# Values of two groups made in one stretch, with one group of scores made ahead

**Profile.** The page is one execution under the profiler, slowest core; times in us unless marked ns, Lnnn a source line. Parts: engine busy times, 40 slices in busy tenths (PEclk is TensorE's granted clock), DMA queues, the critical chain, the costliest instruction groups (busy, mean ns, idle before and its releaser), DMA issues.

```text
span 197.7 us, 4163 instructions
## 1 busy us (share of the span) xinstructions
PE 186.3 (94%) x1261; PEld 146.4 (74%) x1262; DVE 167.3 (85%) x495; ACT 136.1 (69%) x376; POOL 64.3 (33%) x159
## 2 busy tenths in 40 slices
PE   7998999899799999999999999999999999998970
PEld 2686789878678696968677696968778696967750
DVE  6799787887998888989797987989898888978684
ACT  2723540176898878979696978879798877978430
POOL 7380461210371226033421603161261205021242
PEclk9969999999999999999999999999999999999997
DMA  5849800000001192064109203710741282010003
GB/s 140 229 107 317 297 7 0 0 3 2 0 23 39 57 266 60 3 148 174 55 21 269 93 3 109 218 53 8 199 154 28 76 246 59 5 53 3 0 0 106
DMA packets 20243, 17.94 MB, mean 91 GB/s; under 512 B 5877, under 2 KB 16254, under 8 KB 20222
## 3 DMA queue, kind: packets, MB, share of 16 engines
q1 hardware_dynamic: 19422, 17.29, 30.0%
q10 hardware_dynamic: 800, 0.39, 0.7%
HBM read 16.93 MB, written 0.75 MB: 89 GB/s over the span
## 4 chain that ended last, share of the span: by engine, by line
PE 80%; DVE 8%; issue 3%; ACT 3%; DMA 2%; SPq 1%; POOL 1%; POOLq 1%; DVEq 0%; ACTq 0%
PE bank L912 61%; PE bank L1092 17%; DMA gate_sb<-L_cond_w_gate_dram 2%; DVE hidden L651 1%; ACT hidden L567 1%; DVE neg_s L802 1%; DVE score L675 1%; POOL x_sb L484 1%; ACT q_both L535 1%; DVE xn L854 1%; POOLq L61 1%; PE bank L1007 0%; DVE x_sb L864 0%; PE bank L1157 0%; PE bank L1031 0%
## 5 line engine op out<-in xcount | busy, mean ns | idle before, releaser
L567 ACT ACTIVATE hidden<-neg_s,neg_max 128x512 f32<-128x512 f32 (+3 forms) x128 | 70.9, 555 | 17.0 <-DVE neg_max L802 15.1
L802 DVE CUSTOM_DVE_ANT_0 neg_s<-bank,bias_sb,neg_null_now 128x512 f32<-128x512 f32 (+3 forms) x128 | 65.7, 546 | 12.9 <-PE bank L912 12.4
L1092 PE MATMUL bank<-ident,hidden 128*128 128x128 f32 x320 | 48.5, 275 | 0.1
L912 PE MATMUL bank<-k_hi,q_both 128*128 128x512 f32 (+3 forms) x128 | 45.4, 360 | 2.3 <-DVE q_both L739 1.1
L1092 PEld LDWEIGHTS bank<-ident,hidden 128*128 128x128 f32 x320 | 36.5, 141 | 2.6 <-issue 0.4
L912 PE MATMUL bank<-probsT,v_sb 128*64 128x256 f32 (+3 forms) x264 | 38.0, 431 | 0.0
L912 PE MATMUL bank<-k_lo,q_one 65*128 65x512 f32 (+3 forms) x128 | 37.5, 323 | 0.0
L912 PEld LDWEIGHTS bank<-k_hi,q_both 128*128 128x128 f32 x128 | 24.2, 189 | 10.4 <-issue 5.7
L264 ACT ACTIVATE probsT<-bank 128x512 f32<-128x512 f32 x40 | 23.6, 590 | 9.1 <-PE bank L1092 8.8
L912 PEld LDWEIGHTS bank<-probsT,v_sb 128*64 128x64 f32 x264 | 16.4, 136 | 17.2 <-issue 15.4
L266 DVE COPY probsT<-bank 128x512 f32<-128x512 f32 x40 | 27.5, 687 | 1.5 <-PE bank L1092 0.6
(11 more groups left out here) (148 smaller groups left out, 236.2 us busy)
## 6 DMA issues: line engine op xcount, KB each, us to landing
bias_sb<-fside_16xSxS_dram SPq DMA_DIRECT2D x8, 512.0 KB, 5.8
inv_wide<-inv_dram SPq DMA_DIRECT2D x28, 128.0 KB, 2.9
bias_sb<-fside_16xSxS_dram SPq DMA_DIRECT2D x8, 384.0 KB, 4.8
bias_sb<-fside_16xSxS_dram SPq DMA_DIRECT2D x8, 256.0 KB, 3.9
bias_sb<-fside_16xSxS_dram SPq DMA_DIRECT2D x8, 128.0 KB, 3.2
wq_sb<-L_cond_Wq_dram SPq DMA_DIRECT2D x1, 512.0 KB, 4.3
wo_sb<-L_cond_Wo_dram SPq DMA_DIRECT2D x1, 512.0 KB, 8.6
out_dram<-x_sb SPq DMA_DIRECT2D x3, 128.0 KB, 1.8
```

The lines of the kernel that those rows point to most:

```text
L567: nc.scalar.activation(probs[:, b, h, at_t[t]:at_t[t] + w], neg_s[:, (b + i) % 2, off:off + w], ACT.Exp, bias=neg_max[:, b, h * QT + t:h * ...
L802: nc.vector.tensor_tensor_reduce(out=neg_s[:, (b + i) % 2, off:off + w], in0=S_BANK[(b + i) % 2][:, off:off + w], in1=bias_sb[:, par, h, a ...
L912: return nc.tensor.matmul(o, a, b, start=start, stop=stop, skip_group_check=loose)
L1092: last = nc.tensor.transpose(T_BANK[(b + i) % 2][:, cols(c)], probs[:, b, h, at:at + P], ident[:])
```

**Timings so far.**

- median of 3 runs: 200.2 us
- lowest run: 199.26 us
- the profiled execution: its time / its span: 199.6 us / 197.7 us
- mean granted clock of TensorE: 0.986
- busy: TensorE (PE): 186.3 us, 94% of the span
- busy: VectorE (DVE): 167.3 us, 85%
- busy: ScalarE (ACT): 136.1 us, 69%
- busy: GpSimd (POOL): 64.3 us, 33%
- the chain that ended last: PE 80%, DVE 8%, issue 3%, ACT 3%

**Computes.**

```python
q = (xn @ Wq).reshape(b, n, H, DH).transpose(0, 2, 1, 3) * scale
k, v = ...                                # one head, a null key and value ahead
sim = jnp.einsum('bhid,bjd->bhij', q, k) + bias
sim = jnp.where(causal_mask, neg, sim)
sim = jnp.where(mask_p[:, None, None, :], sim, neg)
attn = jax.nn.softmax(sim, axis=-1)
out = jnp.einsum('bhij,bjd->bhid', attn, v)
out = out.transpose(0, 2, 1, 3).reshape(b, n, INNER) @ Wo
return layernorm(out, g_out)
```

**Change tried.** At the end of each second group (b = 1, slot 4) TensorE makes the values of the two groups before it, one after the other, the second group's into PV_BANK and the first group's into X_BANK; no values are made at the end of the first group. Ahead of that stretch it makes the scores of slot 0 of the next pair, and VectorE and ScalarE do their parts of that slot there too. The projections move one group later, the second group's normalisation to slot 4, and the transposes of that slot stand behind the values.

```diff
--- before.py
+++ after.py
@@ -171,6 +171,7 @@
         bank = [ctx.enter_context(nc.psum_tensor(f"bank{i}", [P, S], f32)) for i in range(8)]
         S_BANK, T_BANK, PV_BANK, X_BANK, F_BANK = bank[0:2], bank[2:4], bank[4], bank[5], bank[6:8]
         LAST_BANK = [PV_BANK, S_BANK[0]]
+        VALUES_BANK = [X_BANK, PV_BANK]
         GATE_BANK, UP_BANK, Y_BANK, W_BANK = bank[0:2], bank[2:4], bank[4:8], bank[6:8]
 
         ld = {n: sem("ld_" + n) for n in ("x", "x_second", "router", "gate", "up", "down", "sgate", "sup", "sdown",
@@ -234,6 +235,10 @@
 
             q, c = (p, 1) if b == 0 else (p + 1, 0)
             return (q, c) if q < PAIRS else None
+
+        def made_early(p, b, i):
+
+            return (b, i) == (0, 0) and 0 < p < PAIRS
 
         def ordinal(p, b):
             return B * p + b
@@ -597,8 +602,10 @@
                         done = lagged(p, b, i, LAG)
                         if done and (done[1] + done[2]) % 2 == 0:
                             evacuate(act, *done)
-                        if p < PAIRS:
+                        if p < PAIRS and not made_early(p, b, i):
                             exp_slot(p, b, i)
+                        if (b, i) == (1, SLOTS - 1) and p + 1 < PAIRS:
+                            exp_slot(p + 1, 0, 0)
                         if p < PAIRS and last and i == 0:
                             null_weight(*last)
 
@@ -831,7 +838,7 @@
                     dve.wait_ge(inv_in[b], 32 * p + 32)
                 else:
                     dve.wait_ge(wide_ok, b + 1)
-                nc.vector.tensor_tensor(headsT[:, half(b)], PV_BANK[:], inv_wide[:, b, :], ALU.mult).then_inc(head_ok, 1)
+                nc.vector.tensor_tensor(headsT[:, half(b)], VALUES_BANK[b][:], inv_wide[:, b, :], ALU.mult).then_inc(head_ok, 1)
 
             def last_stats(n, part):
 
@@ -870,10 +877,14 @@
                 for b in range(B):
                     for i in range(SLOTS):
                         one, two = back(p, b, 1), back(p, b, 2)
-                        if two and i == 1 and p < PAIRS:
+                        if two and (b, i) == (0, 1) and p < PAIRS:
                             normalise(*two)
-                        if p < PAIRS:
+                        if p < PAIRS and not made_early(p, b, i):
                             score_slot(p, b, i, par, j)
+                        if (b, i) == (1, SLOTS - 1) and p + 1 < PAIRS:
+                            score_slot(p + 1, 0, 0, 1 - par, j + par)
+                        if two and (b, i) == (1, SLOTS - 1) and p < PAIRS:
+                            normalise(*two)
                         if (p, b) == (0, 0):
                             if i == 0:
                                 tokens_lo(1, bank[3])
@@ -1102,12 +1113,17 @@
                 tiles_k, banks = PIECES[piece]
                 for i in banks:
                     evacuated(pe, p, b, i)
-                if piece == 0 and any_step(p, b, 1):
-                    pe.wait_ge(head_ok, n)
+                if piece == 0 and b == 1 and any_step(p, b, 2):
+                    pe.wait_ge(head_ok, n - 1)
+                if piece == 0 and b == 0:
+                    if p + 1 < PAIRS:
+                        pe.wait_ge(qlo_ok[0], 2 * p + 4)
+                    else:
+                        pe.wait_ge(wide_ok, 1)
                 for k in tiles_k:
                     w = (QT - k) * P
                     for h in range(2):
-                        last = mm(PV_BANK[h * D:(h + 1) * D, k * P:S], v_sb[:, b * QT + k, :],
+                        last = mm(VALUES_BANK[b][h * D:(h + 1) * D, k * P:S], v_sb[:, b * QT + k, :],
                                   probsT[:, b, h, at_j[k]:at_j[k] + w], k == 0, k == 2, loose=True)
                 last.then_inc(pv_ps, 1)
 
@@ -1187,12 +1203,22 @@
                 for b in range(B):
                     for i in range(SLOTS):
                         one, two = back(p, b, 1), back(p, b, 2)
-                        if p < PAIRS:
+                        if p < PAIRS and not made_early(p, b, i):
                             scores(p, b, i)
                         done = lagged(p, b, i, LAG)
                         drain = p == PAIRS
-                        if i == 3 and two and not drain:
-                            project(*two)
+                        three_back = back(p, b, 3)
+                        if i == 3 and three_back and not drain:
+                            project(*three_back)
+                        if drain and (b, i) == (0, 0):
+                            project(*three_back)
+                        if (b, i) == (1, SLOTS - 1) and not drain:
+                            if p + 1 < PAIRS:
+                                scores(p + 1, 0, 0)
+                            for step_back in (two, one):
+                                for piece in range(len(PIECES)):
+                                    if step_back:
+                                        weigh_values(*step_back, piece)
                         if (p, b) == (0, 0):
                             second_batch(i)
                         if done:
@@ -1201,9 +1227,6 @@
                             inverse_wide(1)
                         if (p, b, i) == (PAIRS - 1, B - 1, 3):
                             inverse_wide(0)
-                        if i == SLOTS - 1 and one and not drain:
-                            for piece in range(len(PIECES)):
-                                weigh_values(*one, piece)
                         if drain and (b, i) == (0, 1):
                             project(*two)
                         if drain and (b, i) == (0, 4):
@@ -1213,6 +1236,8 @@
                         if i == 2 and p < PAIRS and following(p, b) and (p, b) != (0, 0):
                             q, c = following(p, b)
                             pe.wait_ge(wq_split, q + 1)
+                            if two and b == 0:
+                                pe.wait_ge(head_ok, ordinal(*two) + 1)
                             pe.wait_ge(*((qlo_ok[0], 2 * q + 2) if c == 1 else (qlo_ok[1], 2 * q)))
                             queries(q, c, q % 2, X_BANK)
                         if p == 0 and b == 1:
```

**After the run.** Change in run time: +20.5%.

The changed kernel takes 241.43 us (median of 4 runs, 239.14 to 243.93) against 199.89 us before: 1.205 times as long, with a 95% interval of 1.199 to 1.211. The ratio goes by the fast runs; one slow run of each kernel, 243.93 us and 371.26 us, is left out of it.

The account below looks back on a forecast made before the run. The prediction took TensorE to set the pace. A wait of 1.2 us less 0.4 us saved, 0.8 us a pair over 7 merged pairs, added about 5.5 us to 199.6 us: 205 us, range 199 to 209.

Parts of the forecast that it names:

- TensorE sets the pace, and what follows the values loses the time they gave: TensorE runs without a gap, 17.74 us a pair; VectorE caught up during the 2.30 us before the second group's first slots.
- Merging saves 0.4 us a pair: At the values stretches, one entry less saves 0.19 us and the exit an estimated equal amount, 0.4 us a pair.
- The bank of the queries and the later projections cost no wait: X_BANK and projections one stretch later should cost no wait, as a whole values stretch stands between each pair of users.
- Scores of the second group's slot 1 wait 1.1 to 1.4 us for VectorE's minimum of the first group's slot 4: These scores reuse slot 4's bank; TensorE comes 1.5 us too early, VectorE about 0.3 us earlier: 1.1 to 1.4 us a pair.
- The slot made ahead frees VectorE: Slot 0 made ahead puts VectorE about 0.3 us earlier; if over a microsecond, the wait vanishes, giving about 197 us.
- The sum: Per pair, 1.2 us of wait less 0.4 us saved is 0.8 us; 7 merged pairs add about 5.5 us.

**Why the prediction failed.**

**The cause.** Both moves took the values out from between the queries and the scores that read them. The queries are made in slot 2 of a group, then copied by ScalarE, VectorE and GpSimd; the scores of the next group read the copies. In the kernel before, 2.3 us of values stood between, and that was the time that the copies needed. Its timeline shows it: values from 111.36 us, the first scores that read these queries at 113.66 us, and around them the copies (TensorE, VectorE, GpSimd):

```profile
110.80 0.62 PE L1092 MATMUL bank<-ident,hidden 128*128 128x128 f32 x4
111.36 2.37 PE L912 MATMUL bank<-probsT,v_sb 128*64 128x512 f32 x16
...
110.89 1.41 DVE L739 SCALAR_TENSOR_TENSOR q_both<-bank,q_both 64x512 fp32r<-64x512 f32 x2
...
112.08 1.34 POOL L462 CAST q_one<-q_both 64x512 fp32r<-64x512 f32 x2
```

VectorE's part is ready at 112.30 us and GpSimd's at 113.42 us, 0.24 us before the scores. Scores made early, as the change makes them, stand ahead of those values and of the transposes too, so here at about 110.8 us, an estimate, and 2.6 us too early. The changed kernel waits 1.5 to 3.9 us there, seven times, 19.2 us in all. At the second group the values are gone altogether, and its scores wait another 8.7 us for VectorE's part. These 27.9 us account for the 27.0 us that TensorE is idle longer; the stretches of values that run at a lower clock behind the first kind of wait, 10.9 us, are the main part of the 14.2 us that it is busy longer. Undoing one half at a time confirms it: the merged values alone took 210.7 us, the early scores alone in the kernel before 220.5 us, both together 241.4 us. So the early scores add 30.7 us to the merged values, and they are the main cause. Each half alone cost 10.8 and 20.6 us, 31.4 in sum; most of the 10 us beyond that is TensorE's busy time, which grew by 14.2 us with both, by 4.6 with the early scores alone and not at all with the merged values alone.

**TensorE sets the pace, and what follows the values loses the time they gave.** Right: in the kernel before it ran without a gap through a pair of 17.74 us, while VectorE was busy for 15.63 us of it.

**Merging saves 0.4 us a pair.** Right in size. In the kernel before a stretch and its entry cost 2.49 us between the work around it (101.94 to 104.79 us less 0.36 us of transposes), twice 4.98 us. With the values merged and nothing else the two cost 4.61 us (113.92 to 118.89 us less 0.36; 113.92 is 0.11 us after the start of the last scores' matmul, as at 101.94 us in the kernel before), 0.37 us less. The pair got no shorter by it: it took 18.97 us, 17.74 plus the whole wait of 1.23 us, so that the saving went into small waits further on, such as one of 0.20 us for an exponential ahead of a transpose.

**The bank of the queries and the later projections cost no wait.** Right as far as it went; no wait for either shows. But the prediction listed the users of that bank and not the readers of the queries that are made in it, and there both losses were.

**Scores of the second group's slot 1 wait 1.1 to 1.4 us for VectorE's minimum of the first group's slot 4.** The time was right, what TensorE waits for was not. All its waits for such minima came to 0.3 us in the changed kernel. One slot earlier, in each pair, it already waits for VectorE's part of the queries, which VectorE makes straight ahead of that minimum, as in one pair of the changed kernel:

```profile
117.48 1.41 DVE L746 SCALAR_TENSOR_TENSOR q_both<-bank,q_both 64x512 fp32r<-64x512 f32 x2
118.92 0.62 DVE L809 CUSTOM_DVE_ANT_0 neg_s<-bank,bias_sb,neg_null_now 128x384 f32<-128x384 f32 x1
119.47 0.08 DVE L809 DVE_READ_ACCUMULATOR2_ANT neg_max<- 128x1 f32 x1
119.47 0.34 DVE L809 CUSTOM_DVE_ANT_0 neg_s<-bank,bias_sb,neg_null_now 128x128 f32<-128x128 f32 x1
119.74 0.08 DVE L809 DVE_READ_ACCUMULATOR2_ANT neg_max<- 128x1 f32 x1
```

The queries are ready at 118.89 us and slot 0's scores start at 118.94 us; the minimum ends at 119.82 us and slot 1's scores start at 119.87 us. Without the wait of 1.23 us for the queries TensorE would have come to slot 1 at about 118.6 us, an estimate, 1.2 us ahead of the minimum: the forecast wait is there, hidden behind the other. That the two are of one size is luck. VectorE ends the minimum 0.93 us after the queries, and TensorE happens to need 0.93 us from slot 0 to slot 1.

**The slot made ahead frees VectorE.** This was the step that sank the number. The prediction took the early scores for a help of 0.3 us and never asked whether their own inputs would be there, so their waits stood at nothing in the sum. In the changed kernel these waits took 19.2 us, and the slower stretches behind them another 10.9 us. With only the early scores added to the kernel before, TensorE waited 13.8 us for GpSimd's copies and 1.53 us for VectorE's. With the copies moved ahead of the bias masking in GpSimd's list, and nothing else altered in the changed kernel, the wait fell from mostly 2.3 to 3.3 us to 0.66 us and the time to 217.8 us.

**The clock.** It stood in no term of the sum. In the changed kernel the granted clock averages 0.72 over the stretch of values that follows a wait of 2.42 us: it is 0.50, that is 1.2 GHz, from 129.20 to 131.60 us, and 1.00, that is 2.4 GHz, from 132.40 us to its end. The stretch took 6.22 us instead of 4.53. Multiplying zeros during the wait gave 8.7 us back. The Trainium skill's page "TensorE: Matmul & The Clock Gate", section "HAM oscillation — how this bites in real kernels", describes a kernel in which waits between bursts of matmuls slow the clock again and again; the trace agrees, with the clock dipping in six of the seven pairs that have early scores.

**The sum.** 0.8 us a pair was predicted and 5.9 us came (41.5 us over 7 pairs): about 4.0 us of waits and 2.0 us of longer busy time. The forecast of slower held; the 205 us and the range up to 209 did not.

**What to carry to other kernels.**

When work moves ahead or out from between two others, list every input of what then comes earlier, find for each the moment at which the trace has it ready, and compare it with the new start; a slack of 0.24 us in the kernel before says that nothing can move 2 us ahead. Follow inputs to the end of their chain: here the last copy stood in GpSimd's list behind work that waits for a transfer, on an engine busy for a third of the span. Where TensorE comes to wait ahead of a long stretch, add the price of a lower clock in that stretch; here it came due in six cases of seven.

**What the runs showed of the hardware.**

A wait can cost most of itself again behind it: 2.42 us of waiting was followed by a stretch that was 1.69 us longer (6.22 against 4.53 us). The windows view of the zero-filled kernel has both cases side by side (columns: the stretch, its length, busy time and instructions of TensorE, weight load, VectorE, ScalarE, GpSimd, then the granted clock, the DMA share and GB/s).

```profile
125.20:129.70 4.50, 4.50 (x34) 2.09 (x33) 1.45 (x3) 0.82 (x2) 0.00 (x0) 1.00 0.01 4
148.30:154.50 6.20, 6.20 (x34) 2.80 (x33) 1.45 (x3) 0.82 (x2) 0.00 (x0) 0.72 0.00 0
```

The first stretch stands behind zeros and a wait of 0.55 us and has the full clock, the second behind zeros and a wait of 1.65 us and has 0.72. In the changed kernel, behind the wait of 2.42 us that ends at 127.75 us, the fall comes only later: the scores still have the full clock, and the values after them lose it and get it back.

```profile
127.75:128.38 0.63, 0.63 (x2) 0.26 (x2) 0.00 (x0) 0.00 (x0) 0.38 (x2) 1.00 0.01 3
129.20:131.60 2.40, 2.40 (x12) 1.00 (x10) 0.05 (x2) 0.81 (x2) 0.00 (x0) 0.50 0.00 0
132.40:134.50 2.10, 2.10 (x18) 0.81 (x14) 0.69 (x1) 0.00 (x0) 0.00 (x0) 1.00 0.00 0
```

The length of the wait alone doesn't settle it. In the changed kernel one stretch behind a wait of 2.34 us ran in 4.53 us, those behind 2.42 us and more took 6.2 to 7.0 us, and one group's values behind 1.53 us took 4.06 us instead of 2.37. With the early scores alone in the kernel before, values behind waits of 2.69 and 2.75 us took the usual 2.37 us. Why these escaped was not tried.
